# An embedding MLP: one-hot columns of the next field one phase earlier, differences before picks, digits in three phases

### Which function is being tuned?

```python
dense_out = relu(dense_x @ w1 + b1) @ w2 + b2                      # dense_x 2048x13, D = 64
emb = vmap(lambda t, idx: t[idx], in_axes=(0, 1), out_axes=1)(tables, sparse_x)   # 26 tables of 12500x64
interaction = concatenate([emb.reshape(2048, 26 * 64), dense_out], axis=1)
logits = relu(interaction @ tw1 + tb1) @ tw2 + tb2                 # tw1 has 16 columns
out = sigmoid(logits)
```

### Which lines change?

- `make_onehot` of the next field's first two tiles moves from the short last phase to the phase of the sixth pair (index 5), one phase earlier at that point; the keys and last columns are made one phase earlier to match, but for the first field's keys.
- `difference` stands ahead of the four picks.
- Row numbers and the row digits of the later fields move into the run-up, ahead of `take(1)`; the other digits are split over phases 1 and 2, the constants go to phase 3, and the digits are turned and stored in two halves.
- The run-up is 15 matmuls of 512 columns in place of 54 of 128.
- Held chunks add their two fields to two halves of the PSUM tile, which are summed at the end by one more copy and one more addition.
- The estimates of the build-time table of chunks differ a little.

```diff
-    DENSE_PHASE = 2
+    DENSE_PHASE = 3
-    FIRST_PHASE, PHASE, LAST_PHASE, ADD, ISSUED, GATHER, LANDS = 13.5, 4.9, 1.9, 0.45, 4.3, 1.272, 4.3
+    FIRST_PHASE, PHASE, LAST_PHASE, ADD, ISSUED, GATHER, LANDS = 13.0, 4.95, 1.8, 0.43, 5.0, 1.276, 4.5
...
-        RUN_UP = 54
-        STORE_PHASE = 1
-        ROWS_PHASE = 2
+        RUN_UP = 15
+        STORE_PHASES = (0, 2)
+        ROWS_PHASE = 1
-        LAST_COLUMNS_PHASE = 3
-        KEY_PHASES = (4, 5)
+        LAST_COLUMNS_PHASE = 2
+        KEY_PHASES = (3, 4)
+        FIRST_KEY_PHASES = (4, 5)
...
             for n, q in enumerate(ORDER):
-                if n == 0:
-                    take_key(0)
-                    take_key(1)
-                elif n < BANKS - 1:
-                    take_key(n + 1)
+                if n < 2:
+                    take_key(2 * n)
+                    take_key(2 * n + 1)
...
-                if n == 0:
+                if n == 1:
                     high(0)
...
-                s, i = divmod(m + 1, FIELD_PHASES)
-                made = [s * WHOLE + PAIR * i + k for k in range(PAIR)] if m + 1 < PHASES and i < PAIRED else []
+                s, i = divmod(m, FIELD_PHASES)
+                first = s * WHOLE + PAIR * (i + 1)
+                made = [first + k for k in range(PAIR)] if i < PAIRED and first < LOOKED_UP * WHOLE else []
...
+            act.wait_ge(chunk_added, len(CHUNKS))
+            act.activation(held_second[:, :], held_ps[UNITS:SIDES * UNITS, 0:P], ACT.Copy).then_inc(held_taken, 1)
...
             turn_table(1)
+            index_rows(slice(1, TILES), TILES - 1,
+                       sparse_sb[:, :].rearrange("p (t f) -> p t f", f=F)[:, 1:TILES, 0:GATHERED])
+            lookup_digits(1, LOOKED_UP)
             take(1)
...
                     take(m + LEAD)
+                if m + LEAD < PHASES:
+                    difference(m + LEAD)
                 if i == PAIRED and s < LOOKED_UP - 1:
                     for n in range(BANKS):
                         pick(s, n)
-                if m + LEAD < PHASES:
-                    difference(m + LEAD)
                 if m == 0:
-                    lookup_digits(1, LOOKED_UP)
+                    turn_digits(0)
                     whole_h()
+                if m == 1:
                     other_digits()
-                if m == 1:
-                    index_rows(slice(1, TILES), TILES - 1,
-                               sparse_sb[:, :].rearrange("p (t f) -> p t f", f=F)[:, 1:TILES, 0:GATHERED])
+                if m == 2:
+                    end_digits()
+                    turn_digits(1)
+                if m == 3:
                     other_constants()
...
-                    pe.matmul(looked_ps[BANKS - 1][:, 0:P], ones16[:, :], ones16[:, :], start=True, stop=True)
+                    pe.matmul(looked_ps[BANKS - 1][:, :], ones16[:, :],
+                              ones16[:, :].rearrange("p (o n) -> p o n", o=1).to_broadcast([P, BANK // P, P]),
+                              start=True, stop=True)
...
-                for k, f in enumerate(PAIRS[pair]):
-                    for d in range(DBLKS):
-                        last = pe.matmul(held_ps[0:UNITS, 0:P], w_bd[:, f * DBLKS + d, :], embT[:, n % TURNED, d, k, :],
+                for d in range(DBLKS):
+                    for k, f in enumerate(PAIRS[pair]):
+                        last = pe.matmul(held_ps[k * UNITS:(k + 1) * UNITS, 0:P], w_bd[:, f * DBLKS + d, :], embT[:, n % TURNED, d, k, :],
```

More of the change, by code:

```diff
@@ L193, in embedding_mlp_kernel @@
         digits = sb("digits", [P, LOOKED_UP, DIGITS, TILES], f16)
-        digitsT = sb("digitsT", [P, LOOKED_UP * 2 * SUB], f16)
+        digitsT = sb("digitsT", [P, 2, LOOKED_UP * SUB], f16)
         e_bc = sb("e_bc", [P, BANKS_HALF * BANK], f16)
@@ L221, in embedding_mlp_kernel @@
         result = picked_sum[0:QS, 3 * BANK:4 * BANK]
+        held_second = both_sides[:, LAST_TG * P:BANK]
         hidden_ps = pb("hidden_ps")
@@ L257, in embedding_mlp_kernel @@
         digits_turned = sem("digits_turned")
-        digits_stored = sem("digits_stored")
+        digits_stored = [sem(f"digits_stored{k}") for k in range(2)]
         rows_loaded = sem("rows_loaded")
@@ L290, in embedding_mlp_kernel @@
         picked_added = sem("picked_added")
+        held_taken = sem("held_taken")
         held_summed = sem("held_summed")
@@ L365, in _ @@
             load_table(1)
-            sp.wait_ge(digits_stored, DMA)
+            for stored_digits in digits_stored:
+                sp.wait_ge(stored_digits, DMA)
             load_ends(0)
@@ L490, in _ @@
                     make_onehot(w)
[L491 to L494, removed]
+                if m in STORE_PHASES:
+                    k = STORE_PHASES.index(m)
+                    act.wait_ge(digits_turned, k + 1)
+                    act.dma_start(digits_dram.rearrange("s k (p j) -> p s k j", p=P)[:, :, k, :],
+                                  digitsT[:, k, :].rearrange("p (s j) -> p s j", j=SUB)).then_inc(digits_stored[k], DMA)
                 if m == ROWS_PHASE:
-                    act.wait_ge(digits_stored, DMA)
+                    act.wait_ge(digits_stored[0], DMA)
                     load_digits(act, 1, 0, row_bc[:, :, :].bitcast(f16), rows_loaded)
@@ L599, in other_digits, with end_digits, turn_digits @@
                 link(dve.tensor_tensor(h_moved[:, :, :], h_apart[:, :, :], beyond[:, :, :], ALU.mult))
-                dve.tensor_tensor(digits[:, :, HH, :], h_moved[:, :, :], h_whole[:, :, :], ALU.add)
+            def end_digits():
+                link(dve.tensor_tensor(digits[:, :, HH, :], h_moved[:, :, :], h_whole[:, :, :], ALU.add))
                 link(dve.scalar_tensor_tensor(digits[:, :, E1, :], e_i, 1.0, beyond[:, :, :], ALU.add, ALU.mult))
+            def turn_digits(k):
                 dve.wait_ge(digits_zeroed, 1)
-                dve.transpose(digitsT[:, :], digits[:, :, :, :].rearrange("p s k t -> p (s k t)")).then_inc(digits_turned, 1)
+                dve.transpose(digitsT[:, k, :].rearrange("p (s j) -> p s j", j=SUB),
+                              digits[:, :, 2 * k:2 * (k + 1), :].rearrange("p s k t -> p s (k t)")).then_inc(digits_turned, 1)
             def other_constants():
@@ L771, in _ @@
                         sum_picked(s - 1, n)
-                if s + 1 < LOOKED_UP and i in KEY_PHASES:
-                    for q in range(2 * (i - KEY_PHASES[0]), 2 * (i - KEY_PHASES[0]) + 2):
+                key_phases = KEY_PHASES if s else FIRST_KEY_PHASES
+                if s + 1 < LOOKED_UP and i in key_phases:
+                    for q in range(2 * (i - key_phases[0]), 2 * (i - key_phases[0]) + 2):
                         make_key(s + 1, q)
@@ L787, in _ @@
             dve.tensor_tensor(second_side[:, last_cols], held_ps[0:UNITS, 0:P], second_side[:, last_cols], ALU.add)               .then_inc(held_summed, 1)
+            dve.wait_ge(held_taken, 1)
+            dve.wait_ge(held_summed, 1)
+            dve.tensor_tensor(second_side[:, last_cols], held_second[:, :], second_side[:, last_cols], ALU.add)\
+               .then_inc(held_summed, 1)
             dve.wait_ge(picked_added, BANKS)
@@ L790, in _ @@
                 if cols.stop == BANK:
-                    dve.wait_ge(held_summed, 1)
+                    dve.wait_ge(held_summed, 2)
                 dve.tensor_tensor(both_sides[:, cols], hidden_ps[0:UNITS, cols], second_side[:, cols], ALU.add)                   .then_inc(sides_summed, 1)
@@ L871, in add_held @@
                 pe.wait_ge(embT_ready, n + 1)
-                for k, f in enumerate(PAIRS[pair]):
-                    for d in range(DBLKS):
-                        last = pe.matmul(held_ps[0:UNITS, 0:P], w_bd[:, f * DBLKS + d, :], embT[:, n % TURNED, d, k, :],
-                                         start=n == HELD[0] and k == 0 and d == 0,
-                                         stop=n == HELD[-1] and k == len(PAIRS[pair]) - 1 and d == DBLKS - 1)
+                for d in range(DBLKS):
+                    for k, f in enumerate(PAIRS[pair]):
+                        last = pe.matmul(held_ps[k * UNITS:(k + 1) * UNITS, 0:P], w_bd[:, f * DBLKS + d, :], embT[:, n % TURNED, d, k, :],
+                                         start=n == HELD[0] and d == 0, stop=n == HELD[-1] and d == DBLKS - 1)
                 last.then_inc(chunk_added, 1)
```

### What did one profiled run look like?

One profiled execution on the slowest core, in us unless ns is written; L12 is line 12 of the kernel. 1 busy time (PEld: TensorE's weight loads), 2 busy tenths in 40 slices (PEclk: granted clock), 3 DMA queues, 4 the chain that ended last, 5 costly groups with the idle time before them and its releaser, 6 DMA issues.

```text
span 386.0 us, 5388 instructions
## 1 busy us (share of the span) xinstructions
PE 353.5 (92%) x1904; PEld 239.9 (62%) x1904; DVE 252.2 (65%) x492; ACT 264.8 (69%) x215; POOL 253.4 (66%) x270
## 2 busy tenths in 40 slices
PE   7686997997999799989979997999899799979996
PEld 6354755674777477557747774775577467746762
DVE  8389556567855865785678558557856776476631
ACT  3565848974984797398739847883977397659811
POOL 7743777777777777777777777777777777720000
PEclk9698999999999999989999998999899989999999
DMA  8994979429735943892397359537923973320000
GB/s 208 168 355 76 232 125 345 81 26 277 243 25 113 310 123 27 202 317 27 33 291 222 28 98 320 130 25 192 325 32 26 281 239 47 34 15 0 2 0 1
DMA packets 67239, 54.26 MB, mean 141 GB/s; under 512 B 19978, under 2 KB 63114, under 8 KB 67214
## 3 DMA queue, kind: packets, MB, share of 16 engines
q1 hardware_dynamic: 54860, 44.81, 36.6%
q0 software_dynamic: 8192, 8.40, 20.5%
q10 hardware_dynamic: 4162, 0.72, 0.9%
HBM read 53.74 MB, written 0.17 MB: 140 GB/s over the span
## 4 chain that ended last, share of the span: by engine, by line
PE 77%; DVE 9%; ACT 6%; SPq 3%; issue 2%; DMA 2%; ACTq 0%; DVEq 0%
PE looked_ps L852 55%; PE projected_ps L833 13%; DVE picked L694 5%; ACT onehot L446 4%; PE hidden_ps L886 3%; DMA table_end<-in_L_rec_tables 2%; SPq L315 2%; PE projected_ps L827 1%; ACT parts L467 1%; PE projected_ps L874 1%; SPq L362 1%; DVE diff L670 1%; PE hidden_ps L924 1%; DVE own L662 1%; PE looked_ps L864 1%
## 5 line engine op out<-in xcount | busy, mean ns | idle before, releaser
L418 POOL DMA_INDIRECT emb<-in_L_rec_tables,row_index x256 | 250.1, 977 | 87.5 <-issue 77.4
L852 PE MATMUL looked_ps<-onehot,parts 128*128 128x512 f32 x960 | 249.5, 410 | 22.0 <-ACT onehot L446 18.0
L446 ACT ACTIVATE onehot<-key,bias 128x2048 fp32r<-128x2048 int16 (+1 forms) x123 | 235.7, 1955 | 21.4 <-PE looked_ps L852 19.8
L852 PEld LDWEIGHTS looked_ps<-onehot,parts 128*128 128x128 f32 x960 | 177.2, 192 | 87.0 <-ACT onehot L446 25.1
L467 ACT ACTIVATE parts<-diff 128x256 fp32r<-128x256 f32 x60 | 24.6, 410 | 77.3 <-DVE diff L670 75.2
L656 DVE STREAM_TRANSPOSE tableT<-table 128x1024 f32<-128x1024 f32 x60 | 74.2, 1236 | 1.0 <-DMA table_end<-in_L_rec_tables 0.7
L833 PE MATMUL projected_ps<-tableT,w_bd 128*64 128x256 f32 x480 | 68.7, 409 | 5.3 <-DVE tableT L656 5.3
L662 DVE STREAM_TRANSPOSE own<-projected_ps 128x256 f32<-128x256 f32 x60 | 26.3, 438 | 68.2 <-PE projected_ps L833 68.0
L833 PEld LDWEIGHTS projected_ps<-tableT,w_bd 128*64 128x64 f32 x480 | 30.5, 142 | 38.0 <-issue 23.6
L683 DVE TENSOR_TENSOR parts<-diff,parts 128x256 fp32r<-128x256 f32 x60 | 24.9, 415 | 19.9 <-ACT parts L467 19.9
L694 DVE SCALAR_TENSOR_TENSOR picked<-h_bc,part_f,looked_ps 128x512 f32<-128x512 f16 x36 | 24.5, 743 | 7.4 <-PE looked_ps L864 7.2
(11 more groups left out here) (104 smaller groups left out, 80.8 us busy)
## 6 DMA issues: line engine op xcount, KB each, us to landing
table<-in_L_rec_tables SPq DMA_DIRECT2D x9, 3072.0 KB
h_bc<-digits_dram SPq DMA_DIRECT2D x10, 512.0 KB, 6.9
emb<-in_L_rec_tables,row_index POOLq DMA_INDIRECT x256, 3.7
row_bc<-digits_dram SPq DMA_DIRECT2D x8, 512.0 KB, 5.1
e_bc<-digits_dram SPq DMA_DIRECT2D x20, 128.0 KB, 4.9
table<-in_L_rec_tables SPq DMA_DIRECT2D x1, 1536.0 KB
table<-in_L_rec_tables SPq DMA_DIRECT2D x1, 1024.0 KB, 7.7
table<-in_L_rec_tables SPq DMA_DIRECT2D x1, 512.0 KB, 3.9
```

The source lines that it names most:

```text
L418: pool.indirect_dma_start(out=emb[:, tg % BUFFERS, f, t4 * D:(t4 + 1) * D], out_offset=None, in_=rows_v, in_offset=bass.IndirectOffsetOnAx ...
L446: act.activation(onehot[:, (s * WHOLE + g) % SLOTS, cols], key[:, s % 2, cols], ACT.Sigmoid, bias=bias[:, g:g + 1], scale=-STEEP).then_inc ...
L852: last = pe.matmul(looked_ps[q][:, :], parts[:, m % PART_SLOTS, part, k * P:(k + 1) * P], onehot[:, (s * WHOLE + g) % SLOTS, q * BANK:(q + ...
```

### How fast was the old version?

| | before |
|---|---|
| median of three runs | 389.87 us (387.9 to 391.39) |
| the profiled execution's own time, its span | 388.03 us, 386.0 us |
| mean granted TensorE clock | 0.967 |
| TensorE matmuls busy | 353.5 us (92%) |
| ScalarE busy | 264.8 us (69%) |
| VectorE busy | 252.2 us (65%) |
| one 2048-column one-hot tile on ScalarE | 1955 ns |
| the run-up, 54 matmuls of 128 columns | 5.47 us, from 1.06 us |

### What happened to the run time?

Faster: a run takes 7.2% less time than it did.

The changed kernel takes 361.31 us (360.73 to 361.83, 4 runs) beside 389.0 us (387.9 to 391.39, 4 runs) for the kernel before; the ratio is 0.928, with a 95% interval of 0.923 to 0.933. The profiled execution took 361.83 us, with a span of 359.9 us and a mean granted TensorE clock of 0.978.

The account below looks back on a forecast made before the run. The prediction took TensorE, busy 92% of the span, to bound the kernel. From 389.9 us it took 17 us for waits, 5 us for the first field and 2 us for the end: 366 us, between 361 and 374.

Parts of the forecast that it names:

- the waits at the changes of fields, priced at 17 us: At nine changes of fields, TensorE's 2.0 us waits for ScalarE's one-hot tiles (18.0 us) vanish, except part of the first: minus 17 us.
- one mechanism: At the changes of fields, both tiles made a phase earlier and the 0.42 us difference ahead of the picks remove the waits.
- the picks would still pace the next field's first look-ups: At each change of fields, VectorE's four picks (2.72 us) keep pacing the first look-up; no gain claimed there.
- Part of the first wait was to stay: At the first change of fields, part of TensorE's wait for one-hot tiles remains because its keys keep their old phases.
- The first field was to give 5 us: Digits fit VectorE's 4.63 us idle; the 3.29 us table wait goes; earlier look-up and fewer slow matmuls: minus 5 us.
- The run-up was to be neutral: In the run-up before the first field's work, the wider matmuls were expected to be about neutral.
- The held chunks were to give 2 us: At the end, four held chunks in two PSUM halves save about 2 us; extra copy and addition run under `add_picked`.
- The strongest way to be slower: ScalarE, waiting in the sixth pair's phase, stops TensorE 3 us per field, not 2: about 395 us; slower had chance 0.02.

### Why was the prediction right in direction and too high by 4.7 us?

**The main cause of the measured outcome.** TensorE bounds the kernel, and at each of nine changes of fields it stood 2.0 us for a one-hot tile. ScalarE makes that tile only after the high part, which waited for a difference that VectorE computed behind four picks of 2.72 us together. The slow clock behind some of these waits came on top. With the difference alone moved ahead of the picks the kernel took 363.5 us beside 390.9 us for the kernel before in that session; with everything but the two edits at the change of fields it took 382.7 us; the whole change takes 361.3 us, beside 389.0 us.

**The step that failed: the waits at the changes of fields, priced at 17 us.** The waits vanished, all nine. The price was wrong: it counted their 18.0 us, less 1 us for the first, and put at nothing what the waiting does to TensorE's clock. In the profiled execution of the kernel before, four of the nine stretches behind the waits were granted 0.83 of full clock; in one of them 8 matmuls took 2.85 us in place of 2.11 us, and the projection 1.93 us in place of 1.08 us. With TensorE kept at work through the same nine waits by matmuls whose product nothing reads, the clock was 1.00 in all nine and nine fields took 6.20 us less. Waits and clock make 24.2 us by these figures. The trace of the kernel with the difference alone moved has 317.78 - 292.69 = 25.1 us less in the nine fields, of which 0.9 us was not separated. The profile page of the kernel before had the signs: a mean granted clock of 0.967, with eights in the row of the clock in the middle of the kernel. The Trainium skill, "TensorE: Matmul & The Clock Gate", Part 1, section "What's actually happening", says that the array's default state is throttled and that activity releases it; the filled waits agree.

**How the waits vanish.** The prediction took the two edits as one mechanism: tiles made while ScalarE has room, and the difference put where VectorE idles 0.50 us. Each was sufficient without the other: 364.4 us with the tiles alone moved, 363.5 us with the difference alone. From the third field on the whole change is no faster than the moved difference alone (261.42 against 261.44 us). The difference itself was as predicted, 0.42 us in the idle time ahead of the picks. That the picks would still pace the next field's first look-ups was right as well: their 16 matmuls took 4.29 us, against 3.96 us elsewhere.

**Part of the first wait was to stay, since the first field's keys keep their phases.** Not as put: TensorE never waited for a tile behind these keys. ScalarE did wait, 3.95 us, since the first field's keys are still made in the sixth pair's phase and the tiles that read them had moved there. Behind that wait stood the dense part's bottom activation, a ScalarE operation which the change had put one phase later, and TensorE waited 1.58 us for it; the 16 matmuls that followed took 5.52 us in place of 3.96 us, at a granted clock of 0.70. The prediction had ScalarE's waits for keys only as its way to be slower, in every field, and did not see this meeting of two edits in the first. With the dense part alone put back one phase, TensorE's wait was gone and the second field's last look-up began 2.8 us earlier in the trace; the kernel took 358.9 us.

**The first field was to give 5 us.** It gave 2.84 us, and 1.0 us of that is the dense part's last matmuls, which had moved into the second field. Row numbers and digits did fit into VectorE's idle time, the first look-up started 1.6 us earlier (11.74 against 13.36 us), and TensorE's wait of 3.29 us for a table turned behind the digits went. The term was sized too large because of what comes next: TensorE now stood 3.83 us for the fourth table part, with a projection of 1.98 us and 16 slow matmuls of 5.97 us behind. VectorE waited for the load of that part in all seven profiled executions of these kernels, from 0.74 to 3.36 us, and began to turn it between 22.2 and 24.0 us. That this load bounds the first field is read from the traces; it was not moved in a run. The slow clock behind the wait varies as well: with everything but the two edits at the change of fields, the same 16 matmuls took 4.75 us and the first field gave 4.3 us.

**The run-up was to be neutral.** The run-up, matmuls on constants that keep TensorE at work until its first data comes, took 5.97 us in place of 5.47 us, and the matmuls that follow it start at 7.11 us in both. What it does for the clock of the first field was not separated.

**The held chunks were to give 2 us.** The end took 1.73 us less. The chunks held back to the end now use two halves of the array (1.09 us in place of 1.96 us for two chunks); the extra copy and addition ended at 354.4 us, under matmuls that ran to 355.3 us.

**The sum by the profiles.** The waits and their clock gave 25.1 us. The first field gave 1.8 us and the end 1.7 us, the moved 1.0 us of dense matmuls left aside, and the late bottom activation took 2.6 us back in the second field. This makes 26.1 us with rounding, the difference between the spans. That the forecast of 24 us came near is partly luck: the waits were priced 8.1 us too low, and against this stood 3.2 us too much for the first field, 0.3 us too much for the end, and a loss of 2.6 us that was not foreseen. By the medians the gain is 27.7 us, since the profiled execution of the kernel before (388.03 us) was faster than most of its runs; 0.9 of the 4.7 us is no more than the kernel before at 389.0 us where the forecast started from 389.9 us.

**The strongest way to be slower.** ScalarE was to wait in order for keys in the sixth pair's phase of every field and hold TensorE for 3 us each time. It did wait there, but in the first field alone; in later fields the keys are made a phase earlier, and the list of waits has no second wait for them.

### What carries over to other kernels?

When the engine that bounds a kernel stops at every turn of a loop, look in each feeding engine for a short operation queued behind a long one; here moving a 0.42 us operation ahead of 2.72 us of others gave nearly the whole gain. Try such a move alone before work is moved between phases. Price the stops of TensorE with the granted clock behind them, since the slow matmuls come on top of the wait. When work moves to a later phase of an in-order engine, look at what it now stands behind, also in the first turn, where inputs are late.

### What was not expected of the hardware?

The slow clock behind a pause of 2.0 us is no certainty: four of nine pauses led to it in the profiled execution of the kernel before, and three of nine in that of the kernel with everything but the two edits at the change of fields. Runs of kernels with these pauses spread over 1.7 to 3.7 us, and over 1.4 us or less once the pauses were gone or filled; the faster runs of a kernel with pauses had, on the whole, the higher mean clock. With the array fully at work through every pause, 81 more matmuls made the kernel 6 us faster in the profile, and its median lies 8.5 us under that of the kernel before (382.38 against 390.89 us); the profiled execution of the kernel before was one of its faster ones (388.03 us, mean clock 0.967, against 0.954 to 0.962 in that session), which may be the rest.
